# Expert 2's first feed-forward layer as seven block products, and its fused map centred ahead of time

## What was changed

- f1 runs through `split_project`: 224 matmuls per stage in place of 256. Its weights come in quarters, their sums are made in stage 0 beside the products and stored, as for m1 and ml1; later stages load 896 KB per group in place of 512 KB.
- The four block sums of z (`sum_z`) are made by VectorE between the normalisation and the gated adds beside c2, in the order of chunks that `CHUNKS` gives. They lie in modx and hA; the held tiles, three in all, lie in stmp and sT.
- In every split product, ScalarE copies P1 into a PSUM bank, and P2's matmuls accumulate on it; the VectorE addition of P1 and P2 and ScalarE's read of a held tile give way to one read of that bank.
- The fused map m2 and its bias are centred over the output features once, in the prologue: 8 sums and 8 subtractions of 1024 elements per partition on VectorE, beside the modulation rows. The store of m2 moves behind the product e1t. The n1 normalisation then has no mean matmuls, no pair sums for them, no mean copies and no subtraction of the mean.

```diff
-SPLIT = {"m2": 4, "m1": 8, "ml1": 16}
+SPLIT = {"m2": 4, "m1": 8, "f1": 8, "ml1": 16}
 B12, B11, B22, B21, T1, T2, T3, T4 = range(8)
+U2 = 2
+ZBANK, VBANK, WBANK = (3, 2), 0, 1
+CHUNKS = (0, 4, 1, 5, 2, 6, 3, 7)
...
-        hflat = hA[:, :, :].rearrange("p k t -> p (k t)").bitcast(F32)
+        hflat = hA[:, :, :].rearrange("p k t -> p (k t)")
         sflat = stmp[:, :, :].rearrange("p k t -> p (k t)").bitcast(F32)
 
         def held(i):
 
-            return hflat[:, i * 512:(i + 1) * 512] if i < 4 else sflat[:, (i - 4) * 512:(i - 3) * 512]
+            return sT[:, :].bitcast(F32)[:, 0:512] if i == U2 else sflat[:, i * 512:(i + 1) * 512]
+
+        def zsum(q, i):
+
+            flat = modx[:, i % 2, :] if i < 2 else hflat[:, (i - 2) * 2048:(i - 1) * 2048]
+            return flat.rearrange("p (kc t) -> p kc t", t=512)
...
+            def bias_mean():
+
+                t.wait_ge(S["dve"], C.at("dve", "b2 split"))
+                p = take("F", "b2m", "dve")
+                for part in range(2):
+                    m = t.matmul(p[:, 0:1], ones[:], b2h[:, part:part + 1], start=part == 0,
+                                 stop=part == 1)
+                m.then_inc(S["mm"], C.sig("mm", "b2m"))
...
             run(a, 8)
+            bias_mean()
             whole_weight("mwv")
...
+                        if nm == "n1":
+                            stat((q, nm, n), p, 4, None, xb[:, 2 + n, :], None, bq)
+                            if p == 3:
+                                frees[bq] = ("act", (q, nm, n, "ln"))
+                            continue
...
-                def split_project(nm, part, groups, stats):
+                def split_project(nm, part, groups, stats, moving=hbuf, sums=hsum,
+                                  ready=("sum", 3)):
...
-                    low, high = hbuf[:, 0:4], hbuf[:, 4:8]
+                    low, high = moving[:, 0:4], moving[:, 4:8]
...
-                        bank = g % 2
+                        bank = ZBANK[g % 2]
...
                         frees[bank] = "act", (q, nm, part, 2 * g + 1, 1)
                         seven("P1", pz, B11, low[:, :, half(0)], True)
                         if g == 0:
-                            t.wait_ge(S["dve"], C.at("dve", (q, "sum", 3)))
-                        pv = claim(2, key + ("v",))
-                        frees[2] = "dve", key + ("C12",)
-                        seven("P5", pv, T1, hsum(q, 0), True)
+                            t.wait_ge(S["dve"], C.at("dve", (q,) + ready))
+                        pv = claim(VBANK, key + ("v",))
+                        frees[VBANK] = "dve", key + ("C12",)
+                        seven("P5", pv, T1, sums(q, 0), True)
                         finish_late()
                         t.wait_ge(S["act"], C.at("act", key + ("p1",)))
-                        seven("P6", pz, T2, hsum(q, 1), False)
+                        seven("P6", pz, T2, sums(q, 1), False)
                         t.wait_ge(S["act"], C.at("act", key + ("p5",)))
-                        seven("P3", pv, B22, hsum(q, 3), False)
-                        pw = claim(3, key + ("w",))
-                        frees[3] = "dve", key + ("C11",)
-                        seven("P2", pw, B21, high[:, :, half(0)], True)
+                        seven("P3", pv, B22, sums(q, 3), False)
+                        user_of[key] = frees[WBANK]
+                        bank_of[key + ("w",)] = WBANK
+                        frees[WBANK] = "act", (q, nm, part, 2 * g + 1, 0)
+                        seven("P2", P[WBANK], B21, high[:, :, half(0)], False)
                         stats(g)
                         t.wait_ge(S["act"], C.at("act", key + ("u2",)))
-                        seven("P7", pz, T3, hsum(q, 2), False)
+                        seven("P7", pz, T3, sums(q, 2), False)
 
                         def last(seven=seven, pz=pz, key=key, slot=slot):
                             t.wait_ge(S["dve"], C.at("dve", key + ("C22",)))
...
 
 
                 t.wait_ge(S["dve"], C.at("dve", (q, "n1", "out", 7, 1)))
-                project("f1", 16, z, "act", 0, nothing)
+                split_project("f1", 0, 8, nothing, z, zsum, ("zsum", 3, 3))
                 for fc in range(8):
                     w = weights((q, "f2", fc), 128)
                     for n in range(2):
...
                         m.then_inc(S["mm"], C.sig("mm", key))
+                        finish_late()
                     release((q, "f2", fc))
...
                 s.wait_ge(S["act"], C.at("act", (nm, n // 2 - 1, 7)))
+                if nm == "m2":
+                    s.wait_ge(S["dve"], C.at("dve", "m2 centred"))
                 s.dma_start(out=fused_sc[nm].rearrange("i p n -> p i n"),
                             in_=flat.rearrange("p (i n) -> p i n", i=n)).then_inc(S[nm + "st"], 16)
 
...
             product("m2", range(2), a)
-            store_images("m2", 4, acc16[:, 0:8192])
             run(a, 8)
             for j in range(2):
                 product("e1t", range(j, j + 1), a, e1t)
...
+            store_images("m2", 4, acc16[:, 0:8192])
             product("e2t", range(2), a, e2t)
             s.wait_ge(S["m2st"], 16)
...
+                def split_evac(nm, part, groups, out, func, bias, means_at, stored=None):
 
                     def hold(g, name, product, bank, tile):
                         key = (q, nm, part, g)
                         s.wait_ge(S["mm"], C.at("mm", key + (product,)))
-                        s.activation(held(3 * (g % 2) + tile), P[bank_of[key + (bank,)]][:],
+                        s.activation(tile, P[bank_of[key + (bank,)]][:],
                                      AF.Copy).then_inc(S["act"], sig(key + (name,)))
+
+                    def finished(g, product, bank, c, n):
+                        key = (q, nm, part, g)
+                        s.wait_ge(S["mm"], C.at("mm", key + (product,)))
+                        s.activation(out[:, c, half(n)], P[bank_of[key + (bank,)]][:], func,
+                                     bias=bias(c)).then_inc(S["act"], sig((q, nm, part, c, n)))
 
                     def summed(g, name, tile, c, n):
                         s.wait_ge(S["dve"], C.at("dve", (q, nm, part, g, name)))
-                        s.activation(out[:, c, half(n)], held(3 * (g % 2) + tile), func,
+                        s.activation(out[:, c, half(n)], held(tile), func,
                                      bias=bias(c)).then_inc(S["act"], sig((q, nm, part, c, n)))
 
                     def second_half(g):
-                        summed(g, "C22", 1, 2 * g, 1)
-                        key = (q, nm, part, g)
-                        s.wait_ge(S["mm"], C.at("mm", key + ("P4",)))
-                        s.activation(out[:, 2 * g + 1, half(1)], P[bank_of[key + ("z",)]][:], func,
-                                     bias=bias(2 * g + 1)).then_inc(
-                            S["act"], sig((q, nm, part, 2 * g + 1, 1)))
+                        summed(g, "C22", g % 2, 2 * g, 1)
+                        finished(g, "P4", "z", 2 * g + 1, 1)
 
                     for g in range(groups):
-                        hold(g, "p1", "P1", "z", 0)
-                        hold(g, "p5", "P5", "v", 1)
+                        if g == 0:
+                            sem, key = user_of.get((q, nm, part, 0), ("dve", None))
+                            s.wait_ge(S[sem], C.at(sem, key))
+                        else:
+                            s.wait_ge(S["act"], C.at("act", (q, nm, part, 2 * g - 1, 0)))
+                        hold(g, "p1", "P1", "z", P[WBANK][:])
+                        if g >= 2:
...
+                        hold(g, "p5", "P5", "v", held(g % 2))
                         for late in waiting:
                             late()
                         waiting.clear()
-                        hold(g, "u2", "P6", "z", 2)
-                        summed(g, "C12", 2, 2 * g, 0)
-                        summed(g, "C11", 0, 2 * g + 1, 0)
+                        if g:
+                            s.wait_ge(S["act"], C.at("act", (q, nm, part, 2 * g - 2, 0)))
+                        hold(g, "u2", "P6", "z", held(U2))
+                        if g == 0 and stored is not None:
+                            s.wait_ge(S["x1st"], stored)
+                        summed(g, "C12", U2, 2 * g, 0)
+                        finished(g, "P2", "w", 2 * g + 1, 0)
                         if g in means_at:
                             means(*means_at[g])
                         waiting.append(lambda g=g: second_half(g))
@@ -1097,20 +1140,23 @@
                         next(work, None)
                 for left in work:
                     pass
-                if q + 1 < NQ:
-                    s.wait_ge(S["x1st"], 16 * (2 * q + 4))
-                if q + 1 < NQ:
-                    s.wait_ge(S["h2st"], 16 * (2 * q + 2))
-                split_evac("m2", 0, 4, z, AF.Identity, lambda c: b2c[:, c:c + 1], {})
```

(145 more changed lines are left out.)

## The program it belongs to

```python
h = layernorm(x) * (1 + ca) + sa;  x = x + ga * attn(h)      # window of 256 keys
h = layernorm(x) * (1 + cb) + sb
e0 = (silu(h @ sw_w1) * (h @ sw_w3)) @ sw_w2                 # 1024 -> 4096 -> 1024
e1 = gelu(sym(h) @ me_c1w) @ me_c2w                          # 1024 -> 2048 -> 1024
syn = h @ ce_syn_w + ce_syn_b
attn = (syn @ ce_wv + ce_bv) @ ce_wo + ce_bo
h2 = layernorm(syn + attn) * n1g + n1b                       # syn + attn = h @ M2 + b2, "m2"
ff = relu(h2 @ ce_f1w + ce_f1b) @ ce_f2w + ce_f2b            # "f1", "f2": 1024 -> 2048 -> 1024
h2 = layernorm(h2 + ff)
e2 = h2 @ ce_gen_w + ce_gen_b
e3 = gelu(h @ ml_w1) @ ml_w2                                 # 1024 -> 4096 -> 1024
x = x + gb * (top-2 softmax mixture of e0..e3)
```

## The kernel as it stood

| | before |
|---|---|
| time, median of 3 runs | 4018.45 us |
| the profiled execution's own time | 4015.55 us |
| its span on the slowest core (core 4) | 4013.8 us |
| spans of the eight cores | 3992.6 to 4013.8 us |
| mean granted TensorE clock | 0.989 to 0.991 |
| TensorE matmul busy | 3864.5 us, 96% |
| VectorE busy | 1675.1 us, 42% |
| ScalarE busy | 1290.4 us, 32% |
| chain of waits | TensorE 92%, DMA 4%, issue 2%, VectorE 2% |

### One profiled run, no edit

One profiled execution on the slowest core, in us unless ns is written; L12 is line 12 of the kernel. 1 busy time (PEld: TensorE's weight loads), 2 busy tenths in 40 slices (PEclk: granted clock), 3 DMA queues, 4 the chain that ended last, 5 costly groups with the idle time before them and its releaser, 6 DMA issues.

```text
span 4013.8 us, 54567 instructions; the slowest of 8 cores (3992.6 to 4013.8 us)
## 1 busy us (share of the span) xinstructions
PE 3864.5 (96%) x18791; PEld 1784.9 (44%) x19156; DVE 1675.1 (42%) x3068; ACT 1290.4 (32%) x2044; POOL 318.8 (8%) x605
## 2 busy tenths in 40 slices
PE   6889899989999999999999999999999999999999
PEld 3434444434444444444444444444444444444444
DVE  1554244365265425265145325255236323343363
ACT  2354323243233223244243223335242220152412
POOL 1100000001000000001000000001000000010000
PEclk9989999999999999999999999999999999999999
DMA  9867553446377645335353735335433844354334
GB/s 185 168 156 150 138 101 90 90 162 132 71 146 172 179 84 126 85 109 128 64 121 115 195 85 126 82 103 126 83 101 91 203 78 76 71 133 81 90 80 130
DMA packets 124136, 472.18 MB, mean 118 GB/s; under 512 B 11993, under 2 KB 18525, under 8 KB 121566
## 3 DMA queue, kind: packets, MB, share of 16 engines
q0 software_dynamic: 86544, 351.84, 42.6%
q1 hardware_dynamic: 34496, 107.49, 7.5%
q10 hardware_dynamic: 2830, 9.33, 0.8%
HBM read 629.58 MB, written 76.02 MB: 176 GB/s over the span
## 4 chain that ended last, share of the span: by engine, by line
PE 92%; DMA 4%; issue 2%; DVE 2%; ACT 0%; another core or an unknown queue 0%; ACTq 0%; DVEq 0%; SPq 0%; POOL 0%; POOLq 0%
PE p L389 36%; PE p L720 27%; PE p L776 16%; PE p L830 5%; PE p L529 3%; PE p L400 1%; DMA stmp<-wmod 1%; PE p L476 1%; DMA wring<-w 1%; PE p L399 1%; DMA xz<-x_fm 1%; DVE gtmp L1294 0%; PE p L508 0%; DMA ml_split<-wring 0%; DMA wring<-ml 0%
## 5 line engine op out<-in xcount | busy, mean ns | idle before, releaser
L720 PE MATMUL p<-u,wring 128*128 128x512 bf16 x5023 | 1112.0, 379 | 7.7 <-DVE hA L1512 2.7
L389 PE MATMUL p<-hbuf,wring 128*128 128x512 bf16 x4000 | 901.3, 381 | 18.6 <-DMA wring<-w 9.8
L720 PEld LDWEIGHTS p<-u,wring 128*128 128x128 bf16 x5120 | 500.0, 98 | 609.3 <-issue 8.2
L389 PEld LDWEIGHTS p<-hbuf,wring 128*128 128x128 bf16 x4096 | 399.5, 98 | 493.8 <-issue 27.8
L1626 DVE TENSOR_TENSOR u<-stmp,p 128x512 bf16<-128x512 bf16 x256 | 176.1, 688 | 763.5 <-PE p L389 663.0
L1088 ACT ACTIVATE stmp<-p 128x512 bf16<-128x512 f32 x256 | 152.8, 597 | 706.2 <-PE p L389 681.5
L776 PE MATMUL p<-hbuf,wring 128*128 128x512 bf16 x1323 | 343.8, 380 | 9.7 <-DVE wring L1480 8.6
L389 PE MATMUL p<-xz,wring 128*128 128x512 bf16 x1506 | 331.2, 379 | 1.6
L1417 DVE SCALAR_TENSOR_TENSOR acc<-gtmp,dcols,acc 128x512 f32<-128x512 f32 x384 | 283.3, 743 | 0.0
L1435 DVE TENSOR_TENSOR gtmp<-p,grow 128x512 f32<-128x512 f32 x192 | 132.7, 691 | 325.5 <-PE p L720 321.9
L1044 ACT ACTIVATE hA<-p 128x512 f32<-128x512 f32 x224 | 132.6, 598 | 417.8 <-PE p L776 412.9
(11 more groups left out here) (198 smaller groups left out, 3256.1 us busy)
## 6 DMA issues: line engine op xcount, KB each, us to landing
wring<-w POOLq DMA_DIRECT2D x192, 512.0 KB, 7.2
wring<-ml_split POOLq DMA_DIRECT2D x48, 896.0 KB, 5.1
wring<-ml POOLq DMA_DIRECT2D x80, 512.0 KB, 8.7
wring<-f POOLq DMA_DIRECT2D x64, 512.0 KB, 5.1
wring<-m_split POOLq DMA_DIRECT2D x36, 896.0 KB, 5.3
wring<-m_sc POOLq DMA_DIRECT2D x44, 512.0 KB, 4.6
wring<-c POOLq DMA_DIRECT2D x40, 512.0 KB, 8.1
xz<-x_fm SPq DMA_DIRECT2D x32, 512.0 KB, 7.3
```

The costliest lines, as they stand in the source:

```text
L389: m = t.matmul(p[:, cols], lhs(k), rhs(k), start=k == 0, stop=k == n - 1)
L720: m = t.matmul(p[:], w[:, k, :], u[:, k, half(n)], start=k == 0, stop=k == 15)
```

## Expected

The prediction took TensorE, busy for 96% of the span, to bound the kernel. It summed 4018.5 - 34.5 (matmuls) + 2 (f1 starts) + 6.5 (prologue) = 3992.5 us and predicted 3992 us, range 3981 to 4006.

## On the chip

Change in run time: -1.1%.

The changed kernel takes 3973.17 us in the median of three runs (3973.11 to 3974.62) against 4018.45 us; its time is 0.9887 of the time before (95% interval 0.9872 to 0.9903), about 45 us less. Of most kernels here some executions ran with four cores at a lower granted clock (0.82 in one of the changed kernel, which took 4687.45 us); every time and ratio in this document is of the others. That is faster than forecast: the forecast was 3992 us, and the measured time lies under the lower end of its range, 3981 us.

What follows compares the result with a forecast made beforehand.

Steps and rivals of the forecast that it cites:

- Fewer matmuls: TensorE, f1 and n1: 128 fewer f1 matmuls save 27.6 us and 32 fewer mean matmuls 6.9 us, together 34.5 us.
- VectorE beside c2: Beside c2, VectorE gains 6.7 us of additions, loses 6.1 us of subtractions; 17.6 us idle should let z's sums be ready.
- I allow 2 us for starts of f1: At f1, expected to keep m1's full-pace pattern, an allowance of 2 us was added for its starts.
- they cost about 6.5 us, and nothing later gives it back: Prologue: m2's 8 subtractions on VectorE, in a stretch without gaps, lose about 6.5 us; the 8 sums can hide in waits.
- The other side: Split products: P2 waiting 0.3 us for its bank in each of 144 groups adds 43 us, about 4035 us; slower: 0.05.

## Review

### Why the prediction was right in direction and too small in size

**Fewer matmuls: right.** The forecast took 27.6 us for 128 matmuls less in f1, and 6.9 us for 32 matmuls less that computed the mean for the n1 normalisation. With only f1 put back to its plain product the mean of the cores rose by 26.8 us. The mean matmuls gave 1.73 us in each of stages 1 to 3, at which rate four stages make 6.9 us. These 34 us are the main cause of the 45 us gained: TensorE had no idle time in f1 to hide anything, and f1 fell from 55.25 to 47.62 us a stage, less 0.87 us that f2 now carries for f1's last block product.

**VectorE beside c2: right.** The forecast held that VectorE would have the sums of z ready before f1 asks for them. They took the place of subtractions of the mean, VectorE stayed at 37 us of 56, and f1 started without a wait.

**The step "I allow 2 us for starts of f1": wrong.** It looked for waits that the new form would add, and at f1 alone, where none came. The change also rewrote the start of the products that were already split, and took waits away. With only that rewriting in the kernel before (P1 copied to a PSUM bank, three held tiles outside hA, a new order of banks, ScalarE's wait for the stores moved behind its first copies), the time was 0.9969 of it (0.9955 to 0.9982), 12.5 us less. The larger part of it is one wait: ScalarE's first copy of m2 went into hA and waited for hA's store to HBM, and TensorE waited 10.0 us for that copy in stage 0, where it now waits 4.9. With only that wait put back into the changed kernel, m2 and m1 took 7.3 us more over stages 0 to 2. The remainder of the rewriting alone, counted without what only moved into a neighbouring stretch, is about 0.9 us in ml1 in each of stages 1 to 3 and 1 us in all in m2. In ml1 of stage 2 on core 4, TensorE waited four times before, 0.18 to 0.40 us each, and once with the rewriting, 0.49 us. This remainder came with the copy to PSUM and the new order of banks, which the runs do not separate.

**The step "they cost about 6.5 us, and nothing later gives it back": wrong.** The prologue ended 0.6 us later than before, at 556.2 us in place of 555.6. Two things were off. The first is the size of a subtraction: it was taken as twice a pass of 512 elements of 407 ns, 0.81 us, and it took 0.48 to 0.52 us for 1024. These rows of the changed kernel's prologue on VectorE (core 4: start, us) show it, the step now 3.06 us where it was 2.67, so that eight subtractions lengthen the stretch by 3.1 us:

```profile
212.22 1.22 DVE L1380 SCALAR_TENSOR_TENSOR gtmp<-modx,w 128x1024 bf16<-128x1024 bf16 x1
...
213.36 0.48 DVE L1317 TENSOR_SCALAR acc<-acc,wvm 128x1024 bf16<-128x1024 bf16 x1
213.76 0.74 DVE L1260 SCALAR_TENSOR_TENSOR sT<-hA,dcols,rstd 128x512 bf16<-128x512 bf16 x1
214.61 0.75 DVE L1264 SCALAR_TENSOR_TENSOR xz<-sT,dcols,xz 128x512 f32<-128x512 bf16 x1
215.28 1.22 DVE L1380 SCALAR_TENSOR_TENSOR gtmp<-modx,w 128x1024 bf16<-128x1024 bf16 x1
```

The trace before the change had better rows for it: the same subtraction of one column over 512 and over 1024 elements (busy us, mean ns), on other tiles, beside the pass of 407 ns that was doubled.

```profile
L1606 DVE TENSOR_SCALAR xz<-xb,vecs_s 128x512 bf16<-128x512 bf16 x128 | 46.7, 407 | 0.0
L1250 DVE TENSOR_SCALAR wring<-wring,wvm 128x512 bf16<-128x512 bf16 x16 | 4.4, 346 | 0.1
...
L1262 DVE TENSOR_SCALAR bvrows<-bvrows,wvm 128x1024 bf16<-128x1024 bf16 x1 | 0.5, 486 | 0.1
```

Twice the length cost 140 ns more, not another 346. The pass of 407 ns multiplies by one column and adds another, and the subtraction has one column. The Trainium skill, "VectorE: DVE Perf Modes", section "What auto-detection actually checks", says that a pass with a single source may run four elements at a time when all is 16-bit data in SBUF and the dimensions fit, and one with two source tensors two at most. The trace agrees for the subtraction, 1024 elements in 0.48 us against 512 in 0.42 us for a pass with two source tensors; the pass of 407 ns has one source tensor too and was hardly faster than that, so here the number of sources alone does not give the time.

The second is that this stretch ends with a transfer and not with VectorE. The wait of 9.8 us on which the forecast built was TensorE's for ScalarE, ScalarE's for VectorE, and VectorE's of 9.57 us for a load of modulation weights. From 176 to 258 us the DMA engines were 97 to 104% busy before the change (core 4, by the profile's share), and at the end of it VectorE waits for the load of the next x, 5.92 us before and 8.88 us after the change. With the sums and subtractions left out of the changed kernel, TensorE reached the 513th weight load of the prologue's products 4.3 us earlier, the 577th, behind the load of the next x, 1.9 us earlier, and the first w2 of stage 0 at the same time. The change also stores the fused map m2 later in the prologue; that brought TensorE forward in front of it (it reached the 449th load 4.8 us earlier than before the change) and held up the transfers beside it: without the passes, the store of x1 took 19.3 us with the late store of m2 and 14.2 with the early one. The Trainium skill, "DMA: Bandwidth & Descriptors", section "Issuing engines are not separate DMA queues", says that transfers started by ScalarE, SyncE or GpSimd run on the same 16 engines and interleave; the trace agrees, as the store of m2 was on ScalarE's queue and the slowed transfers on SyncE's.

**The sum.** The forecast added -34.5, +2 and +6.5 us to -26; the mean of the cores fell by 44.2 us. In its place stand -34.0 us for the matmuls, about -13.6 us at the starts and ends of m2, m1 and ml1 where +2 was allowed, +0.6 us for the prologue where +6.5 was, and +2.7 us in w1/w3 and w2 that the forecast did not have. Of the 13.6 us the rewriting of the split products alone gave 10.9 in the kernel before. The other 2.7 are in stage 0: 1.6 in m2 and m1, mostly a shorter time at the lower clock (up to 1.3 us, an estimate), and 1.1 in ml1, whose second half differs by up to 6.5 us between cores there. The cause of these stays open.

**The other side: did not happen.** The forecast priced a wait of 0.3 us in each of 144 groups, because P2 starts only on a bank that ScalarE has filled. f1's eight groups of 28 matmuls took 47.62 us in every stage, and m2 and m1 73.56 us in each of stages 1 to 3, without a wait in TensorE's timeline. On core 4 TensorE did wait for a copy of P1 in six of the 144 groups: the first of m2 in stage 0, 4.92 us, less than before the change, the first of ml1 in each stage, 0.48 or 0.49 us, and one more of ml1 in stage 0, 0.50 us; together 7.4 us and not 43.

### What to carry to other kernels

When a change rewrites a shared helper, read the first pass through it at every caller, before and after: the steady pace here was already that of TensorE, and the gain that was missed lay in the first group, where a scratch tile shared with a store to HBM made two engines wait in a row. In the stretch of the prologue where the DMA engines were busy throughout, neither sixteen more vector passes nor a moved store changed the start of stage 0 by more than 2 us; find the transfer that ends such a stretch before pricing work in it. Size an elementwise pass by a row of the same operation, operands, type and length, not by doubling another; here such a row, of 486 ns, was in the trace before.

### What the runs showed of the hardware that was not expected

ScalarE copies a 128x512 f32 tile from one PSUM bank to another in 0.57 to 0.60 us, no longer than to SBUF (0.60 us), so that a partial product can be duplicated where the next matmuls accumulate. VectorE subtracted one column from a bf16 tile in 346 ns for 128x512 and in 486 ns for 128x1024. Matmul stretches without waits repeat to 0.01 us: f1 took 47.62 us in all four stages on all eight cores.
